# Where a slot of attention does its value products and its output transposes: an interleave on TensorE rearranged

### What is the reference?

```python
def _L0_xattn_ref(q, k, v):                # b=16, s=256, E=1024
    QH, KVH = (32, 8)
    D = E // QH
    G = QH // KVH
    qh = q.reshape(b, s, KVH, G, D).transpose(0, 2, 3, 1, 4)
    kh = k.reshape(b, s, KVH, D).transpose(0, 2, 1, 3)
    vh = v.reshape(b, s, KVH, D).transpose(0, 2, 1, 3)
    scores = jnp.einsum('bkgsd,bktd->bkgst', qh, kh) * scale
    attn = jax.nn.softmax(scores, axis=-1) / DROPOUT
    out = jnp.einsum('bkgst,bktd->bkgsd', attn, vh)
    return out.transpose(0, 3, 1, 2, 4).reshape(b, s, E)
...
x = x + jnp.tanh(g_xattn[0]) * _L0_xattn_ref(_layernorm(x, axis=-1), ctx_512, ctx_512)
x = x + jnp.tanh(g_ffn[0]) * _L0_ffn_ref(_layernorm(x, axis=-1), L0_ffn_w_cls, ...)
```

### What does the change do?

In each slot the output transposes move from behind the second block of query-major scores to behind the first, ahead of the query transposes, and the first half of the value products moves from between the two blocks of scores to the slot's end, just ahead of the second half. No operation is added or removed, and no wait is changed.

```diff
                     if on(b, 0):
                         scores_t(b, par, kv, 0)
                     scored(kv, 0)
-                    if kv in Q_SLOT and on(b, 2):
-                        q_transpose(b + 2, Q_SLOT[kv])
-                    valued(kv, 0)
-                    if on(b, 0):
-                        scores_t(b, par, kv, 1)
-                    scored(kv, 1)
                     if kv < 3 and on(b, -1):
                         o_transpose(b - 1, kv + KV - 3)
                     if kv >= 3 and on(b, 0):
                         o_transpose(b, kv - 3)
+                    if kv in Q_SLOT and on(b, 2):
+                        q_transpose(b + 2, Q_SLOT[kv])
+                    if on(b, 0):
+                        scores_t(b, par, kv, 1)
+                    scored(kv, 1)
+                    valued(kv, 0)
                     valued(kv, 1)
```

### What did one profiled run look like?

One profiled execution on the slowest core, in us unless ns is written; L12 is line 12 of the kernel. 1 busy time (PEld: TensorE's weight loads), 2 busy tenths in 40 slices (PEclk: granted clock), 3 DMA queues, 4 the chain that ended last, 5 costly groups with the idle time before them and its releaser, 6 DMA issues. The chain is left out here.

```text
span 2357.5 us, 43825 instructions
## 1 busy us (share of the span) xinstructions
PE 2077.2 (88%) x14528; PEld 1218.9 (52%) x14529; DVE 1472.2 (62%) x2517; ACT 1218.0 (52%) x1798; POOL 1002.2 (43%) x1061
## 2 busy tenths in 40 slices
PE   4998989898989509899999989899989899989977
PEld 2554554455545304456556664644646666454454
DVE  4788999989988734345555563733554766453373
ACT  3786777667775413234444553633454655343363
POOL 2136777777776760123322441521342543131152
PEclk9999999999999859999999999999999999999988
DMA  4487667665755636558768785885594997766563
GB/s 130 116 197 176 153 164 177 156 170 158 183 129 129 162 90 198 126 122 216 179 163 214 176 251 137 214 237 140 140 251 106 257 257 175 213 167 178 147 164 90
DMA packets 557527, 401.42 MB, mean 170 GB/s; under 512 B 211030, under 2 KB 478422, under 8 KB 557456
## 3 DMA queue, kind: packets, MB, share of 16 engines
q1 hardware_dynamic: 512400, 328.45, 51.8%
q0 software_dynamic: 45056, 72.09, 14.5%
HBM read 310.94 MB, written 101.06 MB: 175 GB/s over the span
## 5 line engine op out<-in xcount | busy, mean ns | idle before, releaser
L1422 PE MATMUL psum<-xgt,wgu 128*128 128x256 f16 (+3 forms) x6144 | 861.2, 304 | 31.6 <-DVE wgu L1117 21.4
L1422 PEld LDWEIGHTS psum<-xgt,wgu 128*128 128x128 f16 x6144 | 553.3, 99 | 337.8 <-DVE wgu L1117 23.1
L695 POOL TENSOR_TENSOR spare<-spare 128x1 f32<-128x1 f32 x160 | 106.5, 665 | 950.5 <-PE psum L1431 459.1
L1431 PE MATMUL psum<-wdn,apair 128*128 128x512 f16 x1944 | 457.9, 387 | 50.3 <-ACT ys L901 40.1
L985 DVE TENSOR_REDUCE mx<-psum 128x2 f32<-128x512 f32 x512 | 328.9, 684 | 81.5 <-PE psum L1283 78.1
L1192 DVE COPY xgt<-psum 128x1024 f16<-128x1024 f16 x256 | 168.1, 688 | 303.5 <-PE psum L1407 275.5
L1202 DVE SCALAR_TENSOR_TENSOR a<-psum,sg 128x512 f32<-128x512 f32 x128 | 88.1, 689 | 383.7 <-PE psum L1422 383.7
L901 ACT ACTIVATE ys<-psum,slots 128x512 f32<-128x512 f32 x256 | 162.7, 689 | 317.6 <-PE psum L1431 314.5
L806 ACT ACTIVATE prob<-psum 128x512 f32<-128x512 f32 x512 | 276.0, 593 | 88.3 <-PE psum L1296 86.8
L1431 PEld LDWEIGHTS psum<-wdn,apair 128*128 128x128 f16 x1944 | 186.6, 99 | 253.8 <-issue 56.3
L1117 DVE SCALAR_TENSOR_TENSOR wgu<-wraw,wgu 128x1024 f16<-128x1024 f32 x256 | 311.4, 1217 | 0.3 <-DVE token L1098 0.3
(11 more groups left out here) (135 smaller groups left out, 1923.1 us busy)
## 6 DMA issues: line engine op xcount, KB each, us to landing
wraw<-in_L_ffn_w_gate_up_dram SPq DMA_DIRECT2D x256, 512.0 KB, 7.1
wraw<-in_L_ffn_w_down_dram SPq DMA_DIRECT2D x128, 512.0 KB, 6.6
x<-in_x_dram SPq DMA_DIRECT2D x16, 1024.0 KB
qs<-qh SPq DMA_DIRECT2D x256, 64.0 KB
xr<-in_x_dram SPq DMA_DIRECT2D x16, 1024.0 KB
out_dram<-x SPq DMA_DIRECT2D x16, 1024.0 KB, 4.7
pairs<-xs SPq DMA_DIRECT2D x16, 1024.0 KB, 5.5
qs<-ql SPq DMA_DIRECT2D x128, 64.0 KB
```

Source lines behind the costliest of these rows:

```text
L1422: mm = pe.matmul(ps_gu[:, s, h, 0:nt * P], w[:, a, k, :], xgt[:, c, k, 0:nt * P], start=(k == 0 and (a, c) == (0, 0)), stop=(k == KB - 1 a ...
L1431: mm = pe.matmul(psum[:, Y_BANK[i] + n2, :], apair[:, o, k, c * P:(c + 1) * P], w[:, a, k, :], start=(k == 0 and (a, o) == (0, 0)), stop=( ...
```

### How long did it take before?

| | before |
|---|---|
| time, median of 3 (range) | 2364.87 us (2361.93 to 2368.1) |
| profiled execution: its time, span | 2359.29 us, 2357.5 us |
| TensorE matmul busy | 2077.2 us (88%) |
| TensorE weight load busy | 1218.9 us (52%) |
| VectorE busy | 1472.2 us (62%) |
| ScalarE busy | 1218.0 us (52%) |
| GpSimd busy | 1002.2 us (43%) |
| granted TensorE clock, mean | 0.956 |

### What did the forecast say?

In the attention stage TensorE and VectorE wait for one another and neither bounds it alone. A 5 us gain from shorter waits against 3 us of new wait summed to -2 us: 2363 us, range 2345 to 2382.

### Did it help?

About level: a run takes 0.31% more time than it did.

| | before | after |
|---|---|---|
| time, median of 34 runs each (range) | 2363.62 us (2358.45 to 2368.24) | 2370.4 us (2366.8 to 2377.21) |
| ratio, 95% interval | | 1.0031 (1.0025 to 1.0037) |
| profiled execution: its time, span | 2359.29, 2357.5 us | 2370.1, 2368.4 us |
| last output transpose of the attention stage | 802.8 us | 813.3 us |
| first expert transpose | 882.8 us | 892.0 us |

Slower by 0.31%, about 7 us in the median; the two profiled executions lie further apart, 10.9 us in the span. All of that but 0.4 us is there when the attention stage ends (10.5 us); at the first expert transpose it is 9.2 us, and the untouched second stage was 1.7 us longer in this execution.

The account below looks back on a forecast made before the run.

Parts of the forecast that it names:

- The step of the prediction that failed: Attention-stage slots: second scores come 1.14 - 0.61 = 0.53 us earlier, and the next slot's first scores keep their place.
- The gain that was hoped for: A third of VectorE's 0.4 to 0.5 us waits before second scores gained for good: 16 x 0.3 = 5 us.
- the prediction's own argument: Before the next slot's first scores: VectorE's longer wait, 1.16 us at 425.96, would take up what was gained.
- The wait put on the output transposes: Behind the router: new wait for the buffer VectorE frees, 0.2 us, 3 us in 16 steps.
- The strongest way to the other side: Second scores waiting for VectorE leave 0.53 us more values to do, once or twice a step on the chain: 2379 us.

### Why the time went up where a small gain was forecast

**The main cause.** The first half of the value products (1.01 us on TensorE) no longer stands between the two pairs of scores of a slot. There it had covered ScalarE's exponentials. TensorE's second key-major scores can't start before the first exponentials have left their PSUM bank, some 1.9 to 2.0 us behind the first scores in the step's first slot, where ScalarE begins with a query copy; what TensorE still has to do behind that point then adds to the step. Before, 2.63 us were left in that slot; after the change it was 3.13 us, and the slot went from 4.61 to 5.04 us. In a step without other disturbance the slots behind gave back part of it, and the step went from 47.79 to 47.97 us. Four runs bear this out. With the transposes moved and the value products left between the scores the ratio to the kernel before was 1.0004 (0.9995 to 1.0014): the move of the transposes costs nothing. With the value products moved and the transposes left behind the second scores it was 1.0191 (1.0175 to 1.0208), since then only one block of scores covered the exponentials: TensorE stood 0.87 us for them in that slot where it had stood 0.43 us. And with both moves kept, but 1.2 us of ScalarE's query copies put behind the first exponentials, it was 0.9999 (0.9990 to 1.0008) in place of 1.0031 (1.0025 to 1.0037); the same move of the copies in the kernel before gained nothing (1.0007, 0.9998 to 1.0016).

**The step of the prediction that failed.** It said that the second scores of each slot come 0.53 us earlier, the length of the value half less that of the transposes, and that the next slot's first scores keep their place. It took both as TensorE's to decide. In the slot above the second scores came 1.98 us behind the first ones before and 1.91 us after, 0.07 us earlier: ScalarE held them, and the next slot's first scores came 0.43 us later. In the median of ten steps the second key-major scores came less than 0.53 us earlier in four of eight slots (by 0.07, 0.30, 0.12 and 0.31 us). The prediction weighed VectorE against TensorE and put ScalarE at nothing, without a reason. Its busy share (71% in the middle of the stage) and TensorE's wait for its exponentials (3.0 us in the whole kernel) gave no warning: a small wait doesn't say how near the next one is. Before the change the first half of the second scores stood more than 0.3 us behind the end of its exponentials in seven of eight slots; in the slot that mattered it was 0.13 us, and 0.06 us for the other half. That distance was in the trace and would have pointed to the wait, though not by itself to the loss: in the sixth slot it was 0.32 us and 0.06 us, and what that slot and the next one lost (0.24 and 0.44 us), the last slot, in which TensorE stands for VectorE's router, took up (0.66 us).

**The gain that was hoped for** was a third of VectorE's waits of 0.4 to 0.5 us before second scores. Behind the router such a wait of 0.54 us did vanish, and the wait before the next first scores grew from 1.16 to 1.65 us: the prediction's own argument for most of the gain being taken up held for all of it. VectorE's waits for scores in 600 us of the stage rose from 40.8 to 47.8 us in all, and the 5 us that the prediction had counted on from shorter waits didn't come.

**The wait put on the output transposes was right, its cost wasn't seen.** The prediction had 0.2 us a step, 3 us in all, for their wait for VectorE's reciprocal and product of the slot before. The trace shows 0.27 us there. In the time it could not be seen: the kernel in which the transposes alone moved had this wait (2.9 us in 350 us) and the time of before.

**The strongest way to the other side was right in form.** It said that wherever the second scores have to wait, 0.53 us more of value products are still to do, with 2379 us. The waiting is real, but for ScalarE and not for VectorE, and it adds 0.43 us in the step's first slot. That the measured 2370.4 us lies between the forecast and this price is no confirmation of either. Part of this is given back: the sixteen value records in one block took 1.88 us where two blocks of eight took 2.04 us, and the slot that waits for the router takes up what was lost in the slots before it. An ordinary step was 0.2 to 0.3 us longer, some 3 us over the stage.

**The rest of the loss** isn't isolated; the traces show it in long steps. TensorE's granted clock falls to half once a step in both kernels, behind the stand for the router (3.3 us before and 2.5 us after in the step looked at). With the first half of the value products moved it also fell in other places and for longer: four traces of kernels with this move had granted clocks of 0.94 or 0.95 between 300 and 650 us, four without it had 0.96 or 0.97. In the changed kernel that went with steps of 49.6 to 52.0 us; in one of them the sixteen value records took 3.61 us in place of 1.88 us. The Trainium skill ("TensorE: Matmul & The Clock Gate", § HAM oscillation) tells of a matmul kernel in which a wait for a DMA in each iteration brings the clock down in each iteration; these traces have the same pattern, one fall a step behind the wait for the router, which is no DMA's. What brings the additional falls was not isolated: with ScalarE's copy out of the way of the exponentials they were still there (0.95, steps of 49.1 and 51.8 us). That trace was of a 2366.3 us execution, while the median was 2361.43 us, so it doesn't show that such steps are free, nor that the usual execution of that kernel has them. How much of the median's 7 us they make stays open; about 4 us is what the ordinary steps leave, an estimate (7 - 13 steps x 0.25 us). Of the 7.6 us that the later copy gave back, too, its shorter ordinary steps explain 4 us (13 steps x 0.32 us, an estimate).

The Trainium skill ("Perfetto Trace Analysis", § Identifying the Most-Contended Engine) advises to rank engines by occupancy, TensorE by other measures, and to work on the busiest first. In the trace of the kernel before, between 300 and 650 us, ScalarE (249.16 of 350 us) comes behind VectorE (315.94 us) and GpSimd (258.85 us), and its work wasn't changed; still its latency decided. The Trainium skill's same page (§ Optimization Strategy) says to find the semaphore that ends a gap. That leads to ScalarE in the trace of the changed kernel, where the gap stands (10.9 us in all), and hardly in that of the kernel before (3.0 us).

### What carries over to other kernels?

Before moving work out from between two operations that share a buffer, measure in the trace how far the second stands behind the release of that buffer: that distance, and not the wait that is shown, is what can be taken away free. What fills the other engine's latency belongs between them; whatever stands behind a point that another engine releases adds to the cycle, unless a later wait takes it up, as the wait for the router did in part here. When a schedule loses, try the order on the releasing engine as well: here one query copy (two operations) put behind the exponentials gave the whole loss back.

### What did the runs show of the hardware?

- Sixteen value records in one block took 1.88 us on TensorE, two blocks of eight with float16 scores between them 1.02 us each. So joining the blocks saved 0.16 us a slot by itself.
- Half clock has a price one can read. In the changed kernel with the query copy later, one step had no stretch at half clock and took 46.02 us; the step before it, with 3.4 us at half clock, took 47.65 us: 1.6 us less for 3.4 us at full clock, where TensorE's work is on the chain.
- A VectorE operation on two elements per partition took 3.19 us in the median of 16 steps of the kernel before, up to 3.27 us. This is `wsum` (L1054), 0.17 us in the steps where nothing disturbed it; it ended when GpSimd's two tensor operations did (at 416.62 us, GpSimd's at 416.59 us). In the changed kernel it took 1.1 to 1.2 us in eight of 16 steps and the operation two behind it took 1.84 us; both again end with a GpSimd operation. From the timeline of VectorE, after:

```profile
417.47 1.12 DVE L1054 TENSOR_SCALAR wsum<-wsum 128x2 f32<-128x2 f32 x1
418.62 0.17 DVE L1055 RECIPROCAL wrec<-wsum 128x2 f32<-128x2 f32 x1
418.82 1.84 DVE L1056 TENSOR_TENSOR wzero<-wzero,wrec 128x2 f32<-128x2 f32 x1
```

and of GpSimd in the same stretch:

```profile
417.38 1.17 POOL L599 TENSOR_TENSOR ql<-qf,qh 128x512 f16<-128x512 f32 x1
418.50 2.14 POOL L614 TENSOR_TENSOR xs<-xn,xs 128x1024 f16<-128x1024 f32 x1
```

The Trainium skill ("SBUF — State Buffer", § Who interferes with whom) says that VectorE and GpSimd share a pair of ports that one of them holds for its whole instruction while the other is blocked, and that on VectorE this concerns operations in a two-port mode, which `tensor_scalar` can enter, and those with two inputs in SBUF, not others. The rows agree: the `TENSOR_SCALAR` and the `TENSOR_TENSOR` end at 418.59 and 420.66 us, GpSimd's operations at 418.55 and 420.64 us, and the `RECIPROCAL` between them, with one input, took its usual 0.17 us while GpSimd was busy. In the steps looked at this takes 2.6 us (after) to 3.0 us (before) of VectorE's time, just ahead of the maxima for which TensorE stands.
